# Graph attention layer: large and small tiles in turn, pairs of slots summed, ring of 26

## The chip, the cores and the metric

The kernel runs on one core of one Trainium2 chip, and nothing else runs on that core. The metric is the device time of one execution in microseconds (us). The engines are TensorE (PE, with its weight loads as PEld), VectorE (DVE), ScalarE (ACT), GpSimd (POOL) and SyncE (SP). They run their own instruction streams in order and meet at semaphores. Sixteen DMA engines move data between HBM and SBUF.

## The reference

The kernel computes one graph attention layer with a residual and a layer norm. There are N = 4096 nodes with 1024 features, in 16 heads of 64. `adj` is 4096 x 4096 with about 8 ones per row.

```
seq    = x @ W_seq                                    # 4096 x 1024
s1, s2 = per head: seq . a1, seq . a2
scores = leaky_relu(s1[i] + s2[j], 0.2), masked to the neighbours j of i
attn   = softmax(scores) over j
hidden = sum over j of attn[i, j] * seq[j]            # per head
z      = hidden @ W_out + b_out
out    = layernorm(x + elu(z))                        # eps 1e-5
```

## The kernel before, in words

Three stages run one after the other: `project_search_sort`, `hard_rows` and `gather_and_finish`. The change touches the last one alone. The first writes `seq` with its second score (a row of 1040 floats) to a scratch in HBM, and sorts the rows by their number of neighbours into 32 tiles of 128 rows. Tile 0 holds the rows with the most. Each tile has a fixed number of neighbour slots from `capacities`: 18, 14, 13, 12, three of 11, three of 10, four of 9, five of 8, four of 7, four of 6, three of 5 and two of 4, 271 in all.

`gather_and_finish` works through the 32 tiles in the order of `TILES`. Below, "tile i" is the i-th in that order, with K slots. The constants `..._LAG` say how many tiles later a step is placed in its engine's program.

- **POOL** issues one indirect DMA per slot: 128 rows of `seq_scratch` into a buffer of the ring `near` (line 1043, `neighbour`). Gather n waits until the slot n - RING has been read by PE (`unit_turned`). Between the gathers it issues `residual` (the rows of `x` into `y`, line 1050), `root` (the reciprocal square root of the variance, lines 1056 and 1060) and `store` (line 1064). Each of these has a place n in the list of gathers, and waits there in order.
- **DVE** computes the scores of the next tile (`scores`, from line 1100), which wait until all K slots of that tile have landed. It normalises the weights (`weights`), and multiplies each slot by its weight in place (`weigh`, line 1128). Between the slots it does `low` (line 1135: the low half of the hidden rows, PSUM less the rounded half), `add_positive` (1142), `add_negative` (1147), `norm` (1155, 1157) and `shift_by_mean` (1162).
- **PE** adds up the slots and turns them at once: `turn` (line 1217) multiplies each of 8 blocks of 128 x 128 with the identity and accumulates in PSUM (`accT`). This is one unit of work per slot. Between the units it does `project` of the tile two before (lines 1233 and 1239): per half of 512 columns a bias matmul and 24 matmuls (high by high and low by high parts, `hT_hi` with `w_hi` and `w_lo`, then `hT_lo` with `w_hi`).
- **ACT** takes the exponential of the scores (`exponent`, 1262), the high half of the hidden rows (`high`, 1269), reads z twice (`read`, 1276 and 1277: exponential and positive part) and scales the finished rows (`finish`, 1282). At the start it clears every ring buffer once (`clear`, 1257), because gathers leave masked rows unwritten. Gather n < RING waits for clear n.

Of the kernel before, what the change touches and what calls it, by code (L numbers as in the profile page):

```python
# [21 lines left out]
HARD = SLOTS + 1  # L22
UNIT = 16
MOST = 18
RING = 19
STAGE = 6


# [875 lines left out]
                        cp.then_inc(pair_copied, 1)  # L904


SUMS = 3
RESIDUAL_LAG = 1
SUM_LAG = 3
ROOT_LAG = 4  # L910
FINISH_LAG = 5
STORE_LAG = 6
ADD_SLOT = 3
LOW_SLOT = 3


def gather_and_finish(nc, x, stage, w_hi, w_lo, b_out, seq_d, rec_d, out, identf, N, D, NT, KT, ROW):
# [3 lines left out]
    DH = D // HEADS  # L921
    CH = D // 512
    CAPS = capacities(N, NT)
    TILES = [*range(NT - 2, -1, -1), NT - 1]
    COUNT = [CAPS[T] for T in TILES]
    SLOTS_ALL = sum(COUNT)
    OWNER = [(i, s) for i in range(NT) for s in range(COUNT[i])]
# [1 line left out]
    LAST = BASE[-1]  # L929
    PER = KT * 3  # L930
    Z_SCALE = 1.0 / (W_LIFT * H_LIFT)
    UNITS = [[(s,) for s in range(k)] for k in COUNT]
    FIRST_UNIT = [sum(len(u) for u in UNITS[:i]) for i in range(NT + 1)]
    TURNED_AT = {BASE[i] + s: FIRST_UNIT[i] + j + 1 for i in range(NT) for j, u in enumerate(UNITS[i]) for s in u}

    def ring(i, s):
        return (BASE[i] + s) % RING
# [10 lines left out]
    with ExitStack() as ctx:  # L948
# [6 lines left out]
        def sem(name):  # L955
            return ctx.enter_context(nc.semaphore(name))
# [13 lines left out]
        pos = sb("pos", [P, 2, D], F32)  # L970
# [11 lines left out]
        second_i = sb("second_i", [2, 1], I32)  # L982
        second = sb("second", [2, 1], F32)
        lift = sb("lift", [2, P], F16)

        weight_ps = ps("weight_ps", [P, 2, 512], F32)
        weight = weight_ps[:, :, 0:MOST * HEADS].rearrange("p b (k h) -> p b k h", h=HEADS)
# [15 lines left out]
        exp_ready = sem("exp_ready")  # L1003
        weight_ready = sem("weight_ready")
        weighted = sem("weighted")
        unit_turned = sem("unit_turned")
        hT_high = sem("hT_high")
        hT_low = sem("hT_low")
        z_done = sem("z_done")
        z_read = sem("z_read")  # L1010
# [15 lines left out]
        def _(pool):  # L1026
# [18 lines left out]
                                        bounds_check=2 * N - 1, oob_is_err=False).then_inc(near_in[n % RING], 16)  # L1045

            def residual(i):
                if i >= STAGE:
                    pool.wait_ge(out_stored[i % STAGE], 16 * (i // STAGE))
                pool.indirect_dma_start(y[:, i % STAGE, :], None, x, own_rows(i),  # L1050
                                        bounds_check=N - 1).then_inc(x_in[i % STAGE], 16)

            def root(i):
                q = i % 4
# [27 lines left out]
        def _(dve):  # L1082
# [41 lines left out]
            def weigh(i, s):  # L1124
                rows = near[:, ring(i, s), 0:D].rearrange("p (h d) -> p h d", h=HEADS)
                if s == 0:
# [1 line left out]
                dve.tensor_tensor(rows, rows,  # L1128
                                  weight[:, i % 2, s, :].rearrange("p (h o) -> p h o", o=1).broadcast_to([P, HEADS, DH]),
                                  ALU.mult).then_inc(weighted, 1)  # L1130

            def low(i):
                par = i % 2
                dve.wait_ge(hT_high, i + 1)
                dve.scalar_tensor_tensor(hT_lo[:, par, :, :], accT[:, par, :, :], H_LIFT, hT_hi[:, par, :, :],  # L1135
                                         ALU.mult, ALU.subtract).then_inc(hT_low, 1)

            def add_positive(i):
                par, yi = i % 2, y[:, i % STAGE, :]
                dve.wait_ge(z_read, 2 * CH * (i + 1))  # L1140
                dve.wait_ge(x_in[i % STAGE], 16 * (i // STAGE + 1))
                dve.tensor_tensor(yi, yi, pos[:, par, :], ALU.add).then_inc(y_step, 1)

            def add_negative(i):
                par, yi = i % 2, y[:, i % STAGE, :]
                dve.wait_ge(y_step, SUMS * i + 1)
                dve.scalar_tensor_tensor(yi, e[:, par, :], 1.0, yi, ALU.min, ALU.add).then_inc(y_step, 1)

            def norm(i):
# [13 lines left out]
                                         ALU.mult, ALU.mult).then_inc(y_ready, 1)  # L1163

            dve.wait_ge(const_made, 5)
            dve.tensor_copy(second[:, :], second_i[:, :])
# [5 lines left out]
            dve.wait_ge(mask_made, 2)  # L1172
# [5 lines left out]
            weights(0)  # L1178
            for i in range(NT):
                K = COUNT[i]  # L1180
                for s in range(K - 1):
                    weigh(i, s)
                    if s == min(LOW_SLOT, K - 2) and i >= 1:
                        low(i - 1)
                    if s == min(ADD_SLOT, K - 2) and i >= 3:
                        add_positive(i - 3)
                    if s == min(ADD_SLOT + 1, K - 2) and i >= SUM_LAG:
                        add_negative(i - SUM_LAG)
                    if s == min(ADD_SLOT + 2, K - 2):
                        if i >= SUM_LAG:  # L1190
                            norm(i - SUM_LAG)
                        if i >= SUM_LAG + 1:
                            shift_by_mean(i - SUM_LAG - 1)
                if i + 1 < NT:
                    scores(i + 1)
                    if i + 2 < NT:
                        offsets(i + 2)
                weigh(i, K - 1)
                if i + 1 < NT:
                    weights(i + 1)  # L1200
            low(NT - 1)
            for i in range(NT, NT + SUM_LAG):
                add_positive(i - 3)
                add_negative(i - SUM_LAG)
                norm(i - SUM_LAG)
                shift_by_mean(i - SUM_LAG - 1)
            shift_by_mean(NT - 1)

        @block.tensor
        def _(pe):  # L1210
            def turn(i, j):
                par, u = i % 2, UNITS[i][j]
                if j == 0 and i >= 2:
                    pe.wait_ge(hT_low, i - 1)
                pe.wait_ge(weighted, BASE[i] + u[0] + 1)
                for c in range(KT):
                    mm = pe.matmul(accT[:, par, c, :], near[:, ring(i, u[0]), c * P:(c + 1) * P], identf[:, :],  # L1217
                                   start=(j == 0 and c % 4 == 0), stop=(j == len(UNITS[i]) - 1), is_transpose=True,
                                   skip_group_check=True)
                mm.then_inc(unit_turned, 1)  # L1220

            def project(i, first, last):

                par = i % 2
                for m in range(first, last):
                    c, j = m // PER, m % PER
                    if j == 0:
# [25 lines left out]

        @block.scalar
        def _(act):
# [8 lines left out]
            def high(i):  # L1264
# [3 lines left out]
                    act.wait_ge(z_done, CH * (i - 1))  # L1268
                act.activation(hT_hi[:, par, :, :], accT[:, par, :, :], ACT.Copy, scale=H_LIFT).then_inc(hT_high, 1)  # L1269

            def read(i, c):
                act.wait_ge(z_done, CH * i + c + 1)
                par, positive = i % 2, pos[:, i % 2, c * 512:(c + 1) * 512]
                if i >= 2:
                    act.wait_ge(y_step, SUMS * (i - 2) + 2)
# [19 lines left out]
            for i in range(NT):  # L1295
                if i >= 1:
                    high(i - 1)
                if i >= 3:
                    read(i - 3, 1)
                if i >= FINISH_LAG:  # L1300
                    finish(i - FINISH_LAG)
                if i + 1 < NT:
# [32 lines left out]
```

## Time and profile before

| what | value |
|---|---|
| median of 3 runs | 1202.36 us (1200.74 to 1208.21) |
| profiled execution | 1198.79 us, span 1197.1 us |
| PE busy | 1050.0 us (88%) |
| PEld busy | 712.8 us (60%) |
| DVE busy | 907.4 us (76%) |
| ACT busy | 372.6 us (31%) |
| POOL busy | 736.2 us (62%) |
| last stage | from 530.7 us; gathers from 538.9 us; last instruction ends about 1187 us |

Times inside the trace are microseconds from the start of the span. The profiled execution took 1.7 us more than its span. In rows of waits, the engine named first stood idle until the one after the arrow released it. Busy time of matmuls overlaps, so their pace is read from starts, not from durations.

### The profile page before, as it was taken

Reading aid. Unit: us, or ns where it says so; the run is one execution under the profiler, and the core shown is the slowest. Engines: PE = TensorE matmul, PEld = TensorE weight load, DVE = VectorE, ACT = ScalarE, POOL = GpSimd, SP = SyncE. Lnnn points to the kernel's source line nnn. Section 1 sums busy time; section 2 is a strip of 40 time slices with the busy share of each in tenths; the row PEclk is TensorE's granted clock in tenths of the full one; section 3 lists DMA queues with packets and bytes.
Section 4 is the critical chain, followed back from the end, with each engine's and each line's share of the span. In section 5 each row is a group of like instructions: output and inputs, shape, how many; then the busy total and the mean of one; then the engine's idle time right before and its main releaser. Section 6 shows DMA issues by size and latency. Waiting matters only on the chain. (4 is left out here: it accounts for less than half of the span.)

```text
span 1197.1 us, 17610 instructions
## 1 busy us (share of the span) xinstructions
PE 1050.0 (88%) x6888; PEld 712.8 (60%) x6888; DVE 907.4 (76%) x1323; ACT 372.6 (31%) x443; POOL 736.2 (62%) x507
## 2 busy tenths in 40 slices
PE   4999998999997706953999999999999999997992
PEld 1566666666664505953566666666666677665740
DVE  6977767777779147926888888899999999987951
ACT  4155545565651120015122212212212121220122
POOL 7829979999980720007555666666676667665312
PEclk9999999999998956986999999999999999999996
DMA  8458998998999844818977888888899999986312
GB/s 351 154 176 316 356 410 291 333 341 327 332 315 306 257 151 148 281 38 323 324 220 233 267 261 265 293 283 285 298 303 312 313 319 335 323 302 227 97 36 88
DMA packets 100899, 316.93 MB, mean 265 GB/s; under 512 B 11063, under 2 KB 44855, under 8 KB 96724
## 3 DMA queue, kind: packets, MB, share of 16 engines
q0 software_dynamic: 49376, 171.59, 42.7%
q1 hardware_dynamic: 41652, 110.45, 27.3%
q10 hardware_dynamic: 9792, 33.82, 7.4%
q8 instruction: 52, 0.85, 0.3%
q14 instruction: 27, 0.22, 0.1%
HBM read 271.52 MB, written 51.97 MB: 270 GB/s over the span
## 5 line engine op out<-in xcount | busy, mean ns | idle before, releaser
L1043 POOL DMA_INDIRECT near<-seq_scratch,rec x271 | 280.5, 1035 | 191.1 <-PE accT L1217 134.8
L1217 PE MATMUL accT<-identf,near 128*128 128x128 f32 x2168 | 286.0, 276 | 44.0 <-DVE near L1128 43.7
L1128 DVE TENSOR_TENSOR near<-near,weight_ps 128x1024 f32<-128x1024 f32 x271 | 317.7, 1214 | 1.1
L1217 PEld LDWEIGHTS accT<-identf,near 128*128 128x128 f32 x2168 | 256.7, 143 | 98.8 <-DVE near L1128 49.4
L253 POOL TENSOR_TENSOR adj_in<-adj_in,number 128x4096 f32<-128x4096 f32 x32 | 283.2, 8894 | 29.6 <-DMA adj_in<-in_adj_dram 29.6
L529 PE MATMUL seq_ps<-w_hi,xT_hi 128*128 128x352 f16 (+1 forms) x736 | 229.8, 321 | 6.7 <-DVE w_lo L329 6.4
L529 PE MATMUL seq_ps<-w_lo,xT_hi 128*128 128x352 f16 (+1 forms) x736 | 229.7, 321 | 0.0
L1239 PE MATMUL z_ps<-w_out_hi,hT_hi 128*128 128x512 f16 x512 | 195.4, 382 | 0.0
L1239 PE MATMUL z_ps<-w_out_lo,hT_hi 128*128 128x512 f16 x512 | 194.6, 380 | 0.0
L356 DVE MAX8 cand<-adj_in 128x8 f32<-128x1024 f32 x128 | 147.3, 1213 | 21.9 <-POOL adj_in L253 21.6
L532 PE MATMUL seq_ps<-w_hi,xT_lo 128*128 128x352 f16 (+1 forms) x736 | 156.7, 320 | 0.0
L601 ACT ACTIVATE unused<-adj_in 128x4096 bf16<-128x4096 f32 x32 | 115.8, 3618 | 62.1 <-POOL adj_in L253 62.0
L1239 PE MATMUL z_ps<-w_out_hi,hT_lo 128*128 128x512 f16 x512 | 130.1, 379 | 0.0
L1262 ACT ACTIVATE weight_ps<-score 128x128 f32<-128x128 f32 (+11 forms) x32 | 9.2, 287 | 305.0 <-DVE score L1108 305.0
L529 PEld LDWEIGHTS seq_ps<-w_hi,xT_hi 128*128 128x128 f16 x736 | 72.5, 98 | 50.3 <-DVE w_lo L329 7.8
L532 PEld LDWEIGHTS seq_ps<-w_hi,xT_lo 128*128 128x128 f16 x736 | 72.3, 98 | 42.8 <-issue 1.0
L529 PEld LDWEIGHTS seq_ps<-w_lo,xT_hi 128*128 128x128 f16 x736 | 72.4, 98 | 40.7 <-issue 0.6
L337 DVE TENSOR_TENSOR xT_lo<-xT_ps,xT_hi 128x1024 f16<-128x1024 f32 x32 | 39.2, 1224 | 63.2 <-ACT xT_hi L595 62.9
L1269 ACT ACTIVATE hT_hi<-accT 128x1024 f16<-128x1024 f32 x32 | 32.8, 1024 | 158.3 <-PE accT L1217 158.3
L1239 PEld LDWEIGHTS z_ps<-w_out_hi,hT_hi 128*128 128x128 f16 x512 | 50.1, 98 | 51.9 <-issue 15.2
L1239 PEld LDWEIGHTS z_ps<-w_out_hi,hT_lo 128*128 128x128 f16 x512 | 50.1, 98 | 43.7
L1135 DVE SCALAR_TENSOR_TENSOR hT_lo<-accT,hT_hi 128x1024 f16<-128x1024 f32 x32 | 39.1, 1223 | 45.6 <-ACT hT_hi L1269 45.6
(185 smaller groups left out, 1099.4 us busy)
## 6 DMA issues: line engine op xcount, KB each, us to landing
adj_in<-in_adj_dram SPq DMA_DIRECT2D x32, 2048.0 KB, 9.3
seq_scratch<-blank SPq DMA_DIRECT2D x32, 520.0 KB, 11.9
xin<-in_x_dram ACTq DMA_DIRECT2D x32, 512.0 KB, 9.7
values<-seq_scratch SPq DMA_DIRECT2D x4, 4096.0 KB, 15.1
seq_scratch<-seq ACTq DMA_DIRECT2D x28, 520.0 KB, 8.7
near<-seq_scratch,rec POOLq DMA_INDIRECT x271, 5.6
stage<-in_L_gnn_W_seq_dram SPq DMA_DIRECT2D x8, 512.0 KB, 10.7
stage<-in_L_gnn_W_out_dram SPq DMA_DIRECT2D x1, 4096.0 KB, 22.7
```

The lines of the kernel that those rows point to most:

```text
L253: pool.tensor_tensor(adj_in[:, t % ADJS, :], adj_in[:, t % ADJS, :], number[:, :], ALU.mult).then_inc(is_numbered, 1)
L337: dve.tensor_tensor(xT_lo[:, buf, :, :].rearrange("p (b k) i -> p b k i", b=2), xT_ps[:, :, :, :], xT_hi[:, buf, :, :].rearrange("p (b k) ...
L356: mx = dve.max(cand[:, 0, 8 * q:8 * (q + 1)], adj_in[:, t % ADJS, q * QN:(q + 1) * QN])
L529: pe.matmul(seq_ps[:, par, c, 0:width], xT_hi[:, buf, k, :], part[:, k, c * width:(c + 1) * width], start=(k == 0 and part is w_hi), stop= ...
L532: mm = pe.matmul(seq_ps[:, par, c, 0:width], xT_lo[:, buf, k, :], w_hi[:, k, c * width:(c + 1) * width], start=False, stop=(k == KT - 1))
L601: act.activation(unused[:, :], adj_in[:, t % ADJS, :], ACT.Sign, accum_out=degree[:, t:t + 1]).then_inc(summed, 1)
L1043: pool.indirect_dma_start(near[:, n % RING, :], None, seq_d, bass.IndirectOffsetOnAxis(ap=rec[:, TILES[i], s:s + 1].bitcast(U32), axis=0), ...
L1128: dve.tensor_tensor(rows, rows, weight[:, i % 2, s, :].rearrange("p (h o) -> p h o", o=1).broadcast_to([P, HEADS, DH]), ALU.mult).then_inc ...
L1135: dve.scalar_tensor_tensor(hT_lo[:, par, :, :], accT[:, par, :, :], H_LIFT, hT_hi[:, par, :, :], ALU.mult, ALU.subtract).then_inc(hT_low, 1)
L1217: mm = pe.matmul(accT[:, par, c, :], near[:, ring(i, u[0]), c * P:(c + 1) * P], identf[:, :], start=(j == 0 and c % 4 == 0), stop=(j == le ...
L1239: mm = pe.matmul(z_ps[:, c, :], rows[:, par, k, :], part[:, k, c * 512:(c + 1) * 512], start=False, stop=(j == PER - 1))
L1269: act.activation(hT_hi[:, par, :, :], accT[:, par, :, :], ACT.Copy, scale=H_LIFT).then_inc(hT_high, 1)
```

## The change

It has six parts, all in the last stage.

1. **Order.** `TILES` was from few slots to many (4, 5, 5, 5, 6, ... 14, 18, 4). It becomes large and small in turn: 4, 5, 18, 5, 14, 5, 13, 6, 12, 6, 11, 6, 11, 6, 11, 7, 10, 7, 10, 7, 10, 7, 9, 8, 9, 8, 9, 8, 9, 8, 8, 4.
2. **Pairs.** DVE adds two weighted slots into one (`near` plus `near`), and PE turns the sum as one unit. Tiles of 6 to 10 slots have two pairs, those of 4, 5 and 11 to 14 have one, the tile of 18 has none: 51 pairs, 220 units in place of 271.
3. **Low half.** DVE's `low` goes. PE takes the rounded half away from `accT` by two matmuls with minus the identity (`take_high`), and ACT copies what is left (`low` on ACT).
4. **Residual.** `add_positive` goes. ACT writes the positive part straight into `y`, and the gather of `x` adds to it (`compute_op=ALU.add`). So that gather now waits for `z_read`, and it moves from lag 1 to lag 3; `SUM_LAG`, `ROOT_LAG`, `FINISH_LAG` and `STORE_LAG` grow by one.
5. **Scores.** `scores(i + 1)` moves from ahead of the last slot of tile i to slot `scores_at(i)`, which comes out at K - 3 for every tile.
6. **Ring.** 26 buffers in place of 19.

```
@@
-RING = 19
+RING = 26
@@
-SUMS = 3
-RESIDUAL_LAG = 1
-SUM_LAG = 3
-ROOT_LAG = 4
-FINISH_LAG = 5
-STORE_LAG = 6
+SUMS = 2
+RESIDUAL_LAG = 3
+SUM_LAG = 4
+ROOT_LAG = 5
+FINISH_LAG = 6
+STORE_LAG = 7
 ADD_SLOT = 3
-LOW_SLOT = 3
+def units(k):
+    pairs = min((k - 2) // 2, 2) if k <= 10 else int(k <= 14)
+    order = [(0,)]
+    for s in range(1, k):
+        if s > 2 * pairs:
+            order.append((s,))
+        if s % 2 and 1 < s <= 2 * pairs + 1:
+            order.append((s - 2, s - 1))
+    return order
@@
-    TILES = [*range(NT - 2, -1, -1), NT - 1]
+    TILES = [NT - 2, NT - 3, *(t for j in range(NT // 2 - 2) for t in (j, NT - 4 - j)), NT // 2 - 2, NT - 1]
@@
-    UNITS = [[(s,) for s in range(k)] for k in COUNT]
+    UNITS = [units(k) for k in COUNT]
+    def scores_at(i):
+        last = BASE[i + 1] + COUNT[i + 1] - 1 - RING
+        need = [max(u) + len(u) for u in UNITS[i][:max(TURNED_AT.get(last, 0) - FIRST_UNIT[i], 0)]]
+        place = max([COUNT[i] - 3, *need])
@@ POOL
             def residual(i):
-                if i >= STAGE:
-                    pool.wait_ge(out_stored[i % STAGE], 16 * (i // STAGE))
-                pool.indirect_dma_start(y[:, i % STAGE, :], None, x, own_rows(i),
-                                        bounds_check=N - 1).then_inc(x_in[i % STAGE], 16)
+                pool.wait_ge(z_read, 2 * CH * (i + 1))
+                pool.indirect_dma_start(y[:, i % STAGE, :], None, x, own_rows(i), bounds_check=N - 1,
+                                        compute_op=ALU.add).then_inc(x_in[i % STAGE], 16)
@@ DVE, in weigh(i, s)
+                if (s - 2, s - 1) in UNITS[i]:
+                    a, b = near[:, ring(i, s - 2), 0:D], near[:, ring(i, s - 1), 0:D]
+                    dve.wait_ge(weighted, BASE[i] + s)
+                    dve.tensor_tensor(a, a, b, ALU.add).then_inc(pair_added, 1)
-            def low(i):
...
-            def add_positive(i):
...
             def add_negative(i):
-                dve.wait_ge(y_step, SUMS * i + 1)
+                dve.wait_ge(x_in[i % STAGE], 16 * (i // STAGE + 1))
@@ DVE, loop over tiles
-                for s in range(K - 1):
+                for s in range(K):
+                    if i + 1 < NT and s == scores_at(i):
+                        scores(i + 1)
+                        if i + 2 < NT:
+                            offsets(i + 2)
                     weigh(i, s)
-                    if s == min(LOW_SLOT, K - 2) and i >= 1:
-                        low(i - 1)
-                    if s == min(ADD_SLOT, K - 2) and i >= 3:
-                        add_positive(i - 3)
@@ PE
+            def take_high(i):
+                par = i % 2
+                pe.wait_ge(hT_high, i + 1)
+                for c in range(0, KT, 4):
+                    mm = pe.matmul(accT[:, par, c:c + 4, :], minus[:, :], hT_hi[:, par, c:c + 4, :],
+                                   start=False, stop=True, skip_group_check=True)
+                mm.then_inc(high_taken, 1)
@@ PE, loop over units j of tile i
                     turn(i, j)
+                    if j == 1 and i >= 1:
+                        take_high(i - 1)
+            take_high(NT - 1)
             project(NT - 2, 0, ALL)
             project(NT - 1, 0, ALL)
@@ ACT
+            def low(i):
+                par = i % 2
+                act.wait_ge(high_taken, i + 1)
+                act.activation(hT_lo[:, par, :, :], accT[:, par, :, :], ACT.Copy, scale=H_LIFT).then_inc(hT_low, 1)
             def read(i, c):
-                par, positive = i % 2, pos[:, i % 2, c * 512:(c + 1) * 512]
+                par, positive = i % 2, y[:, i % STAGE, c * 512:(c + 1) * 512]
+                if i >= STAGE:
+                    act.wait_ge(out_stored[i % STAGE], 16 * (i // STAGE))
@@ ACT, loop over tiles
+                if i + 1 < NT:
+                    exponent(i + 1)
+                if i >= 1:
+                    low(i - 1)
+                if i >= 2:
+                    read(i - 2, 0)
                 if i >= FINISH_LAG:
                     finish(i - FINISH_LAG)
-                if i + 1 < NT:
-                    exponent(i + 1)
-                if i >= 2:
-                    read(i - 2, 0)
             high(NT - 1)
             read(NT - 3, 1)
+            low(NT - 1)
```

## Rows read from the trace of the kernel before

**Rows 1.** Windows of the last stage (us, busy by engine, PE clock, DMA share, GB/s).
```profile
568.97:1173.39 604.42, 593.20 (x3697) 391.11 (x3696) 519.22 (x719) 133.45 (x213) 358.16 (x365) 0.99 0.79 262
902.41:922.35 19.94, 19.94 (x131) 13.84 (x131) 18.56 (x26) 4.44 (x7) 13.89 (x14) 1.00 0.93 319
```

**Rows 2.** Waits between 569 and 1174 us (total us, times, longest).
```profile
POOL near L1043 <- PE accT L1217: 134.8, 122, 6.2
...
PE accT L1217 <- DVE near L1128: 11.1, 7, 6.5
```

**Rows 3.** Groups by line, 560 to 1197 us (busy us, mean ns, idle before).
```profile
L1128 DVE TENSOR_TENSOR near<-near,weight_ps 128x1024 f32<-128x1024 f32 x267 | 313.0, 1214 | 1.1
...
L1135 DVE SCALAR_TENSOR_TENSOR hT_lo<-accT,hT_hi 128x1024 f16<-128x1024 f32 x32 | 39.1, 1223 | 45.6 <-ACT hT_hi L1269 45.6
L1142 DVE TENSOR_TENSOR stage<-stage,pos 128x1024 f32<-128x1024 f32 x32 | 39.1, 1222 | 6.0 <-ACT pos L1277 6.0
...
L1269 ACT ACTIVATE hT_hi<-accT 128x1024 f16<-128x1024 f32 x31 | 31.7, 1024 | 158.3 <-PE accT L1217 158.3
```

**Rows 4.** Timeline of PE in a tile of 10 slots (start us, us).
```profile
902.41 0.39 PE L1233 MATMUL z_ps<-b_pair,lift 2*128 2x512 f16 x1
...
905.56 1.04 PE L1217 MATMUL accT<-identf,near 128*128 128x128 f32 x8
906.43 0.38 PE L1239 MATMUL z_ps<-w_out_lo,hT_hi 128*128 128x512 f16 x1
...
907.29 0.38 PE L1239 MATMUL z_ps<-w_out_lo,hT_hi 128*128 128x512 f16 x1
...
912.38 0.39 PE L1233 MATMUL z_ps<-b_pair,lift 2*128 2x512 f16 x1
```

**Rows 5.** Timeline of the start of the stage.
```profile
550.11 8.72 ACT L1257 ACTIVATE near<-zero 128x1040 f32<-128x1040 f32 x9
...
558.73 0.22 ACT L1262 ACTIVATE weight_ps<-score 128x80 f32<-128x80 f32 x1
...
566.57 1.05 POOL L1043 DMA_INDIRECT near<-seq_scratch,rec  x1 [0.30 <-issue]
...
568.97 0.39 PE L1233 MATMUL z_ps<-b_pair,lift 2*128 2x512 f16 x1
```

**Rows 6.** Timeline of DVE at the tile of 18 slots.
```profile
1101.04 0.53 DVE L1100 TENSOR_TENSOR score<-near,offset 128x272 f32<-128x272 f32 x2 [8.22 <-DMA near<-seq_scratch,rec]
...
1105.68 4.62 DVE L1128 TENSOR_TENSOR near<-near,weight_ps 128x1024 f32<-128x1024 f32 x4
```

**Rows 7.** Window just behind that wait, with columns as in rows 1.
```profile
1104.00:1108.00 4.00, 3.46 (x12) 2.22 (x13) 3.90 (x7) 2.12 (x5) 0.69 (x1) 0.50 0.00 0
```

**Rows 8.** DMA queue between 880 and 960 us: packets, MB, share of 16 engines.
```profile
q0 software_dynamic: 6987, 24.87, 91.1%
```

**Rows 9.** Line 1050 (the gather of x): from issue to landing.
```profile
DMA to landing us min/median/max: 4.5/6.0/6.9
```

**Rows 10.** Timeline: a gather beside a sum of two SBUF tiles.
```profile
1054.60 1.22 DVE L1147 SCALAR_TENSOR_TENSOR stage<-stage 128x1024 f32<-128x1024 f32 x1
...
1054.73 1.95 POOL L1043 DMA_INDIRECT near<-seq_scratch,rec  x1 [0.30 <-issue]
...
1056.99 0.99 POOL L1043 DMA_INDIRECT near<-seq_scratch,rec  x1 [0.30 <-issue]
```

**Rows 11.** Timeline of the end, behind the last matmul.
```profile
1174.40 2.37 ACT L1282 ACTIVATE stage<-stage,shift,rstd 128x1024 f32<-128x1024 f32 x2
...
1176.48 1.02 POOL L1064 DMA_INDIRECT out_dram<-stage,rec  x1 [31.70 <-ACT stage L1282]
...
1178.42 0.16 DVE L1162 SCALAR_TENSOR_TENSOR shift<-mv,rstd 128x1 f32<-128x1 f32 x1 [10.99 <-POOL rstd L1060]
...
1182.37 0.21 DVE L1157 BATCH_NORM_AGGREGATE mv<-stats 128x2 f32<-128x12 f32 x1
...
1186.05 0.99 POOL L1064 DMA_INDIRECT out_dram<-stage,rec  x1 [0.30 <-issue]
```

More of the change, by code:

```diff
@@ L931, in gather_and_finish @@
     Z_SCALE = 1.0 / (W_LIFT * H_LIFT)
-    UNITS = [[(s,) for s in range(k)] for k in COUNT]
+    UNITS = [units(k) for k in COUNT]
     FIRST_UNIT = [sum(len(u) for u in UNITS[:i]) for i in range(NT + 1)]
     TURNED_AT = {BASE[i] + s: FIRST_UNIT[i] + j + 1 for i in range(NT) for j, u in enumerate(UNITS[i]) for s in u}
+    PAIRS = [(i, u) for i in range(NT) for u in UNITS[i] if len(u) == 2]
+    def scores_at(i):
+        last = BASE[i + 1] + COUNT[i + 1] - 1 - RING
+        need = [max(u) + len(u) for u in UNITS[i][:max(TURNED_AT.get(last, 0) - FIRST_UNIT[i], 0)]]
+        place = max([COUNT[i] - 3, *need])
+        assert place < COUNT[i]
+        return place
     def ring(i, s):
@@ L969, in gather_and_finish @@
         e = flat[:, STAGE * D:(STAGE + 2) * D].rearrange("p (b d) -> p b d", b=2)
-        pos = sb("pos", [P, 2, D], F32)
         stats = sb("stats", [P, 2, CH, 6], F32)
@@ L984, in gather_and_finish @@
         lift = sb("lift", [2, P], F16)
+        minus = sb("minus", [P, P], F16)
         weight_ps = ps("weight_ps", [P, 2, 512], F32)
@@ L1005, in gather_and_finish @@
         weighted = sem("weighted")
+        pair_added = sem("pair_added")
         unit_turned = sem("unit_turned")
         hT_high = sem("hT_high")
+        high_taken = sem("high_taken")
         hT_low = sem("hT_low")
@@ L1165, in _ @@
             dve.wait_ge(const_made, 5)
+            dve.tensor_scalar(minus[:, :], identf[:, :], -1.0 / H_LIFT, None, ALU.mult).then_inc(mask_made, 1)
             dve.tensor_copy(second[:, :], second_i[:, :])
@@ L1171, in _ @@
             dve.tensor_scalar(b_in[:, :], b_in[:, :], B_LIFT, None, ALU.mult).then_inc(mask_made, 1)
-            dve.wait_ge(mask_made, 2)
+            dve.wait_ge(mask_made, 3)
             dve.scalar_tensor_tensor(b_pair[:, :], b_high[:, :], second[:, 0:1], b_in[:, :],
@@ L1194, in _ @@
                 if i + 1 < NT:
[L1195 to L1198, printed above, removed]
-                if i + 1 < NT:
                     weights(i + 1)
-            low(NT - 1)
             for i in range(NT, NT + SUM_LAG):
-                add_positive(i - 3)
                 add_negative(i - SUM_LAG)
@@ L1214, in turn @@
                     pe.wait_ge(hT_low, i - 1)
-                pe.wait_ge(weighted, BASE[i] + u[0] + 1)
+                if len(u) == 2:
+                    pe.wait_ge(pair_added, PAIRS.index((i, u)) + 1)
+                else:
+                    pe.wait_ge(weighted, BASE[i] + u[0] + 1)
                 for c in range(KT):
@@ L1269, in high @@
                 act.activation(hT_hi[:, par, :, :], accT[:, par, :, :], ACT.Copy, scale=H_LIFT).then_inc(hT_high, 1)
+            def low(i):
+                par = i % 2
+                act.wait_ge(high_taken, i + 1)
+                act.activation(hT_lo[:, par, :, :], accT[:, par, :, :], ACT.Copy, scale=H_LIFT).then_inc(hT_low, 1)
             def read(i, c):
                 act.wait_ge(z_done, CH * i + c + 1)
-                par, positive = i % 2, pos[:, i % 2, c * 512:(c + 1) * 512]
+                par, positive = i % 2, y[:, i % STAGE, c * 512:(c + 1) * 512]
                 if i >= 2:
-                    act.wait_ge(y_step, SUMS * (i - 2) + 2)
+                    act.wait_ge(y_step, SUMS * (i - 2) + 1)
+                if i >= STAGE:
+                    act.wait_ge(out_stored[i % STAGE], 16 * (i // STAGE))
                 act.activation(e[:, par, c * 512:(c + 1) * 512], z_ps[:, c, :], ACT.Exp, scale=Z_SCALE).then_inc(z_read, 1)
@@ L1299, in _ @@
                     read(i - 3, 1)
+                if i + 1 < NT:
[4 more added lines that the diff above has]
+                    read(i - 2, 0)
                 if i >= FINISH_LAG:
                     finish(i - FINISH_LAG)
-                if i + 1 < NT:
-                    exponent(i + 1)
-                if i >= 2:
-                    read(i - 2, 0)
             high(NT - 1)
             read(NT - 3, 1)
+            low(NT - 1)
             read(NT - 2, 0)
```

8 lines of the change are left out of this document (removed).

## The prediction, made before the changed kernel was run

> **What bounds the kernel now.** The chain of waits ends in the last store and says little, so I read by stretches. Only the last stage changes, so its time is the whole question. The windows show PE busy for 593.2 of the 604.4 us between its first projection and its last matmul, and DVE for 519.2, ACT for 133 and POOL for 358 [rows 1]. In a tile of 10 slots PE has no gap at all in 19.94 us while DVE is busy for 18.56 and the DMA engines for 0.93 of it [rows 1]. The waits say the same: PE waited for weighted slots for 11.1 us in all, while POOL waited for PE for 134.8 [rows 2] and DVE for the high half for 45.6 [rows 3]. So PE sets the pace, DVE and DMA are close behind it, and a gain has to come out of PE's own work, without a start or an end that grows.
>
> PE's prices are read from starts. A projection matmul comes every 0.215 us (four from 906.43 to 907.29), and a unit of turning takes 0.87 (905.56 to 906.43). Half a tile of 10 takes 9.97 (902.41 to 912.38): 24 matmuls are 5.16, five units 4.35, so the bias costs 0.46 [rows 4]. A tile costs PE 2 x (5.16 + 0.46) = 11.24 us plus 0.87 per unit. For 32 projections and the 262 units behind the first two tiles that is 360 + 228 = 588 us. The window has 593.2 [rows 1]. The 5.6 left over I put down to the clock, which is granted at half speed (0.50, the 1.2 GHz level) in the 4 us behind the 8.22 us wait for the tile of 18 [rows 6, 7].
>
> **Part by part.** All terms are for the time from PE's first projection on.
>
> Pairs on PE: 51 units go, of which two lie in the first two tiles, ahead of the window. 49 x 0.87 = **-42.6 us**. This is on the path, since PE has no gaps.
>
> Pairs on DVE: 51 sums of two SBUF tiles at 1.22, the price of line 1142, are +62. `low` and `add_positive` take away 39.1 + 39.1 [rows 3]. DVE comes to about 519 - 16 = 503 us against PE's 569 (below), so it stays hidden on average. Tile by tile: DVE spends 313.0 / 267 = 1.17 us per slot [rows 3]. In the busy window it has 519.2, less 262 x 1.17 less 78 for the two removed steps, over 30 tiles: 4.5 us of other work per tile. I take 5.2, because the first and last tiles lack some of it. A tile of 10 then needs 11.7 + 2.4 + 5.2 = 19.3 on DVE and 11.24 + 8 x 0.87 + 0.5 = 18.7 on PE. A tile of 7 needs 15.8 and 16.1, a tile of 11 needs 19.3 and 20.4. So in the second half of the stage the two engines are level, in the first DVE gains a lead. I charge **+5** for small waits, between 0 and about the 11.1 us of before [rows 2].
>
> `take_high`: two matmuls of 512 columns per tile. The trace has none that subtracts. The lower bound is two projection matmuls, 0.43, the upper a unit of turning, 0.87 [rows 4]. It is nearest to the projection matmul, so I take 0.5 with the change of weights: 31 x 0.5 = **+15.5** (13.3 to 27). Its wait for `high` is covered within the loop: it stands behind two units and their projection matmuls, some 4 us, and `high` takes 1.02 [rows 3]. Behind the last tile nothing covers it: **+1.5** (1.02, two hand-overs and its own run).
>
> `low` on ACT is 32 x 1.02 [rows 3] on an engine that is busy for 133 of 604 us: nothing. Its order matters more, as it stands behind `exponent(i + 1)`, which waits for the scores. The scores move forward by two slots, so the exponential is there before PE needs the low half. If DVE lost its lead, PE would stand at the first unit of the next tile, which would wait for DVE anyway.
>
> Order: before, the tile of 18 came last but one and PE waited for its gathers. All waits of PE and the slow clock behind them go: -11.2 (604.4 - 593.2) and -5.6, **-16.8**. But the tile of 18 is now the third. Its scores need gather n = 26. POOL issues one every 1.30 us here, and n = 21 starts at 566.57 [rows 5], so n = 26 starts at 573.1. It lands some 6.5 us later, by line 1050's median of 6.0 and maximum of 6.9 [rows 9]: 579.6. From there to the second weighted slot DVE took 4.64 us for this very tile (1101.04 to 1105.68) [rows 6], with one slot of the earlier tile between. Now three slots and one pair sum stand there, three steps more at 1.17: 587.7, and the first slot itself takes it to 589. PE has done the bias and two matmuls (0.9) by then, so its first projection counts as begun at 588.1 and not at 568.97 [rows 5]: **+19.1**. The restart at half clock costs another **+2** (4 us at half speed, as in rows 7).
>
> Ring: seven more clears at 0.97 (8.72 for nine) delay the exponential of the second tile from 558.73 to 565.6 [rows 5]. That holds DVE for 7 us, which the wait for gather 26 would cost anyway: nothing on top, and +7 if that wait were shorter. Later the longer ring lets gathers run further ahead.
>
> Residual: it waits for `read(i, 1)`. That ends about 2.4 us behind the last unit of tile i + 2 (`high` 1.02, two reads of 0.6), while POOL gets there only behind the first unit of tile i + 3 and one gather, 3 to 4 us. So nothing queues behind it in the loop. `add_negative(i)` waits for its landing, but a full tile lies between.
>
> POOL: a gather beside a sum of two SBUF tiles takes 1.95 in place of 0.99 [rows 10]. There were 64 such sums, there will be 83: at most 19 x 0.96 = 18 us more, against 134.8 us of POOL's waits for PE. Nothing.
>
> DMA: the queue moves 24.87 MB in 0.911 of 80 us, 341 GB/s [rows 8], so a residual of 0.52 MB is 1.54 us of all engines. The total from 568.97 on is 0.79 x 604 = 477 us [rows 1]. An adding transfer isn't in the trace. Lower bound of its extra: 0. Upper bound: it fills all engines for its whole 6.0 us to landing [rows 9], 4.5 more each, 143 in all. PE needs some 30 us behind the last landing (the last tile's units and two projections), so DMA decides only from 569 + 477 + x + 30 above PE's end at 1157, that is x = 81, 2.5 us per residual. I take a value below that, so **0**. The Trainium skill's "Collectives: The Full Stack" (The bandwidth ceiling) says that an adding transfer is slower since it reads two sources, which doubles the reads. By it x is about 49 and the sum stays, though with DMA near its limit.
>
> End: behind the last matmul before, ACT reads, finishes one tile (2.37 for two) and POOL stores it at +3.1 us; the variance root behind that store frees DVE at +5.0, the last norm is done at +9.2, the last store starts at +12.7 [rows 11]. After the change the order on POOL is store 26, root 28, residual 30, store 27, root 29, residual 31, and each store waits for a `finish` that comes behind the last read. That puts residual 30 at +5.2 and residual 31 at +8.7, which lands at about +14.7 [rows 9]. Sum and norm take 2.8 to +17.5, root, shift, `finish` and the store ahead put the last store at +21. **+8.3**, with 6 and 11 as ends.
>
> **Sum**: -42.6 + 5 + 15.5 + 1.5 - 16.8 + 19.1 + 2 + 8.3 = **-8.0 us**. On the profiled execution (1198.79) that is 1190.8; on the median of the runs, 3.6 us higher, **1194.4**. With every unknown at its good end it is -17 (take_high at 0.43, no waits, +6 at the end), 1185. With take_high at 0.75 and the start 4 us worse it is +4, 1207.
>
> **Rivals.** A difference under 1% (12 us) can't be told from none.
>
> *DMA becomes the bound* (slower). The place is the gather of x that adds, the point of decision 2.5 us extra per residual. For it: the DMA share is already 0.93 in a tile of 10. Against it: a tile pair takes 17 slots in 35 us, no denser than the 10 slots in 19.94 that PE ran through without a gap. At 3.1 us extra (x = 99) PE ends 18 us later than forecast, 1212; at 4.5 it is +62, 1256. I put it at 1225.
>
> *Start and end cost less than worked out* (faster): the gathers of the tile of 18 are partly masked and land sooner, the end overlaps. Then most of 42.6 + 16.8 - 17 stays: 1183.
>
> *The pairs don't relieve the stage*: DVE loses its lead, because `add_negative` waits for the residual or `shift_by_mean` for the root, and PE waits some 20 us instead of 5: 1209. For it: DVE is level with PE in the second half. Against: the ring of 26.
>
> **Numbers.** Chances: forecast 0.55 (own range 1185 to 1207), DMA 0.20, cheap start and end 0.17, DVE 0.08. Range 1183 to 1220: it leaves out the dearer part of the DMA case and half of the cheap case. Faster by over 1%: 0.17 and 0.14 of the forecast, 0.31. Slower: 0.19 of DMA, 0.05 of DVE and 0.03 of the forecast, 0.27. Within 1%: 0.42.
>
> **What would show it.** PE's units fall to 220 x 8 matmuls and still start 0.87 apart from what follows. PE's first projection runs at 588 and its last matmul ends near 1157. The last store starts 21 us behind that. DMA's share in the middle is under 1.0, and adding gathers land within 7 us. A wait of DVE at line 1147's successor for a DMA, or PE waiting for DVE by more than 15 us behind the first tiles, would make the prediction wrong.

## The result, and the profile after

The changed kernel takes 1183.99 us (median of 4 runs, 1181.81 to 1185.55), against 1201.57 for the kernel before. The ratio is 0.984, with a 95% interval of 0.980 to 0.988 (the two medians alone give 0.985). That is 17.6 us less. The forecast was 8.0 us less, so the direction held and the size did not: the gain is more than twice what I forecast. The time lies inside the range, close to its lower end of 1183.

The profiled execution took 1185.55 us with a span of 1183.8. Windows of the changed kernel (us, busy by engine, PE clock, DMA share, GB/s); the first runs from PE's first projection to its last matmul, as the first of [rows 1] does for before:

```profile
592.37:1151.78 559.41, 558.29 (x3367) 350.76 (x3366) 496.76 (x695) 162.05 (x243) 373.15 (x352) 1.00 0.84 272
...
900.00:1000.00 100.00, 100.00 (x603) 62.61 (x602) 96.83 (x139) 29.49 (x44) 78.54 (x74) 1.00 0.95 315
```

That stretch is 45.0 us shorter (604.42 to 559.41), and PE has no gap in it but 1.1 us, its wait for the high half of the last tile. DVE is at 97% in the middle, DMA at 0.95. Waits in it that bear on the forecast (total, times, longest):

```profile
DVE stage L1162 <- DMA stage<-in_x_dram,rec: 19.7, 6, 7.9
DVE shift L1177 <- POOL rstd L1083: 12.9, 15, 3.7
DVE score L1123 <- DMA near<-seq_scratch,rec: 8.4, 5, 3.5
...
PE accT L1239 <- ACT hT_hi L1293: 1.1, 1, 1.1
```

DVE does wait for the adding gather and for the root, as the third rival had it, but it waits out of its lead: no row has PE waiting for a weighted slot. The start, by its timeline:

```profile
543.39 1.44 POOL L1067 DMA_INDIRECT near<-seq_scratch,rec  x1 [8.14 <-DMA rec<-record_scratch]
...
578.11 0.99 POOL L1067 DMA_INDIRECT near<-seq_scratch,rec  x1 [0.30 <-issue]
...
581.88 0.53 DVE L1123 TENSOR_TENSOR score<-near,offset 128x272 f32<-128x272 f32 x2 [8.55 <-DMA near<-seq_scratch,rec]
...
586.53 1.97 PE L1229 MATMUL accT<-identf,near 128*128 128x128 f32 x8 [12.31 <-DVE near L1151]
...
589.93 10.27 DVE L1151 TENSOR_TENSOR near<-near,weight_ps 128x1024 f32<-128x1024 f32 x9
...
592.37 0.39 PE L1254 MATMUL z_ps<-b_pair,lift 2*128 2x512 f16 x1
...
593.13 1.04 PE L1229 MATMUL accT<-identf,near 128*128 128x128 f32 x8
```

The first projection comes 49.0 us behind the first gather. In the kernel before it was 30.1: the first gather began at 538.86 there, the first projection at 568.97 [rows 5]. The first gather itself is 4.5 us later than before, in stages that are the same code. In the experiments below it begins anywhere from 539.1 (no pairs) to 545.9 (the end), so this is scatter of the execution and not the change. The row at 578.11 is gather 26, the last of the tile of 18. The row at 589.93 begins with the first weighted slot of that tile, and the row at 593.13 is PE turning it. The window behind the restart shows the clock at its 1.2 GHz level, then at full speed:

```profile
586.00:590.00 4.00, 3.47 (x15) 2.94 (x15) 3.90 (x7) 0.61 (x1) 0.00 (x0) 0.50 0.48 173
590.00:592.00 2.00, 2.00 (x11) 2.00 (x11) 2.00 (x2) 0.41 (x1) 0.17 (x1) 0.51 0.00 0
592.00:594.00 2.00, 2.00 (x15) 1.40 (x14) 2.00 (x3) 1.02 (x1) 1.70 (x2) 1.00 0.28 44
```

The end, by its timeline, to be read against [rows 11]:

```profile
1152.79 2.37 ACT L1313 ACTIVATE stage<-stage,shift,rstd 128x1024 f32<-128x1024 f32 x2
...
1154.87 1.06 POOL L1087 DMA_INDIRECT out_dram<-stage,rec  x1 [22.75 <-ACT stage L1313]
...
1157.00 1.60 POOL L1073 DMA_INDIRECT stage<-in_x_dram,rec  x1 [0.20 <-issue]
...
1158.91 1.06 POOL L1087 DMA_INDIRECT out_dram<-stage,rec  x1 [0.30 <-issue]
...
1161.74 1.61 POOL L1073 DMA_INDIRECT stage<-in_x_dram,rec  x1 [0.91 <-issue]
...
1169.16 1.23 DVE L1162 SCALAR_TENSOR_TENSOR stage<-stage 128x1024 f32<-128x1024 f32 x1 [2.73 <-DMA stage<-in_x_dram,rec]
...
1175.45 0.97 POOL L1087 DMA_INDIRECT out_dram<-stage,rec  x1 [0.30 <-issue]
```

Store, gather of x, store, gather of x: the order on POOL's queue is the one worked out. The span ends 32.0 us behind the last matmul (1151.78), before it was 23.7 (1173.39 to 1197.1).

### The profile page after: what moved, and what is told of

It reads as the page before. It is cut to its first block and busy times, and to the rows that moved or that the text cites. A ratio compares the mean times of both kernels' runs of the same rounds, so it can differ in the third digit from the quotient of the medians.

```text
span 1183.8 us, 16914 instructions
## 1 busy us (share of the span) xinstructions
PE 1018.5 (86%) x6544; PEld 674.5 (57%) x6544; DVE 892.6 (75%) x1308; ACT 410.3 (35%) x482; POOL 766.1 (65%) x507
## 5 line engine op out<-in xcount | busy, mean ns | idle before, releaser
L1067 POOL DMA_INDIRECT near<-seq_scratch,rec x271 | 295.9, 1092 | 130.7 <-issue 65.7
L1229 PE MATMUL accT<-identf,near 128*128 128x128 f32 x1760 | 233.7, 277 | 49.8 <-DVE near L1151 49.8
L1229 PEld LDWEIGHTS accT<-identf,near 128*128 128x128 f32 x1760 | 210.8, 144 | 92.6 <-DVE near L1151 51.1
L1260 PE MATMUL z_ps<-w_out_hi,hT_lo 128*128 128x512 f16 x512 | 126.8, 379 | 0.0
L337 DVE TENSOR_TENSOR xT_lo<-xT_ps,xT_hi 128x1024 f16<-128x1024 f32 x32 | 39.2, 1224 | 65.8 <-ACT xT_hi L595 65.4
L1260 PEld LDWEIGHTS z_ps<-w_out_hi,hT_hi 128*128 128x128 f16 x512 | 49.9, 98 | 56.3 <-issue 14.5
L1087 POOL DMA_INDIRECT out_dram<-stage,rec x32 | 44.3, 1384 | 54.5 <-ACT stage L1313 46.6
L1260 PEld LDWEIGHTS z_ps<-w_out_lo,hT_hi 128*128 128x128 f16 x512 | 50.1, 98 | 42.5
## 6 DMA issues: line engine op xcount, KB each, us to landing
values<-seq_scratch SPq DMA_DIRECT2D x4, 4096.0 KB, 15.1
```

Source lines behind the costliest of these rows:

```text
L337: dve.tensor_tensor(xT_lo[:, buf, :, :].rearrange("p (b k) i -> p b k i", b=2), xT_ps[:, :, :, :], xT_hi[:, buf, :, :].rearrange("p (b k) ...
L1067: pool.indirect_dma_start(near[:, n % RING, :], None, seq_d, bass.IndirectOffsetOnAxis(ap=rec[:, TILES[i], s:s + 1].bitcast(U32), axis=0), ...
L1087: pool.indirect_dma_start(out, own_rows(i), y[:, i % STAGE, :], None, bounds_check=N - 1).then_inc(out_stored[i % STAGE], 16)
```

## The experiments

All times are medians; the changed kernel stands at 1183.99. The experiments came in three sets of four, and each set has its own runs of the kernel before: 1203.60 us (7 runs) for the first, 1203.02 (9 runs) for the second, 1202.71 (17 runs, 1199.47 to 1206.98) for the third. Ratios are to these. The changed kernel had 1201.57 beside it. So 2 or 3 us between kernels of different sets are not much more than the sets differ by, and where that matters the traces are compared: the start (first gather to first projection), the stretch (first projection to last matmul) and the end (last matmul to the end of the span). In the changed kernel these are 49.0, 559.4 and 32.0 us.

**Old order of tiles.** The changed kernel with

```
-    TILES = [NT - 2, NT - 3, *(t for j in range(NT // 2 - 2) for t in (j, NT - 4 - j)), NT // 2 - 2, NT - 1]
+    TILES = [*range(NT - 2, -1, -1), NT - 1]
```

> The changed kernel with the old order of tiles (few slots to many), all else kept. Theory A (the order only moves a loss from the end to the start: it costs 19 us at the start and saves the 11 us wait and 6 us of slow clock at the tile of 18): 1178 to 1187 us, beside 1184 for the changed kernel, with PE's first projection some 19 us earlier after the stage's first gather. Theory B (mixing large and small tiles is what made PE run without gaps): PE waits for DVE by 30 us or more in the large tiles at the end, 1195 us or more.

1180.44 us (ratio to before 0.9802, 0.9778 to 0.9826). That is inside the time of theory A and far from B. The median is 3.5 us under the changed kernel's, but the two intervals overlap. The traces say more: the new order doesn't pay. PE waits for DVE once from the first projection on, and the stretch takes 565.25 us:

```profile
PE accT L1229 <- DVE near L1151: 3.9, 1, 3.9
```
```profile
583.07:1148.32 565.25, 560.19 (x3367) 351.90 (x3366) 498.85 (x699) 161.66 (x243) 381.45 (x355) 1.00 0.84 273
```

The first projection comes 38.8 us behind the first gather (544.29 to 583.07). So the new order costs 10.2 us at the start and gives back 5.8 in the stretch. Both parts of theory A missed in size, which had 19 and 17. At the start, something else than the tile of 18 holds the first projection for 8.7 us (38.8 less 30.1); the clears were the candidate. In the stretch, most of the 17 us had already gone by other parts of the change. Whether by the ring or by the pairs, no run shows.

**Low half on DVE.** The changed kernel without `take_high` on PE and `low` on ACT, and with DVE's old `low(i - 1)` behind slot 3.

> The changed kernel with the low half made by DVE again, as before the change: no take_high on PE, no low on ACT. Theory A (PE's work alone counts): 31 x 0.43 us = 13 us less, 1171 us. Theory B (DVE is 97% busy in the second half, so 1.2 us more per tile of some 17.5 us makes it the bound there): 1186 to 1194 us, with PE waiting for weighted slots by 15 us or more.

1190.40 us, 6.4 more. Theory B. PE waits in 18 places, and a window of the second half in which it had no gap now has 6.6 us of them (columns as above), beside a DVE at 98%:

```profile
PE accT L1238 <- DVE near L1151: 17.4, 18, 1.8
```
```profile
900.00:1000.00 100.00, 93.43 (x553) 56.75 (x552) 98.01 (x132) 24.29 (x38) 75.80 (x70) 1.00 0.93 301
```

So 13 us of PE's time bought 39 us of DVE's (32 x 1.22), and at 97% DVE had no room for those.

**No pairs.** The changed kernel with `UNITS = [[(s,) for s in range(k)] for k in COUNT]`.

> The changed kernel with every slot turned alone: 271 units on PE, no pair sums on DVE. Theory A (PE without gaps pays 0.87 us per unit): 51 x 0.87 = 44 us more, 1224 to 1231 us. Theory B (the stage is limited by DVE or DMA as much as by PE): less than 25 us more, under 1209.

1223.16 us, 39.2 more; the expectation asked for 40 to 47, so it is missed by a hair. PE's busy time between first projection and last matmul rises by 42.8:

```profile
585.69:1187.90 602.21, 601.09 (x3759) 395.53 (x3758) 444.33 (x647) 163.80 (x243) 340.29 (x350) 1.00 0.82 252
```

That is 49 units of 0.87 in the window, the price of [rows 4]. The start is 2.4 us shorter (46.6) and the end 1.2 (30.8), which leaves the 39.2. DVE's 52 us less buy nothing in the stretch.

**Pairs alone on the kernel before.** The kernel before with `units(k)`, the pair sum in `weigh` and the wait for it in `turn`.

> The kernel before with the 51 pair sums alone (old order, ring of 19, low and add_positive still on DVE). Theory A (PE's work alone counts): 43 us less than before, 1159 us. Theory B (the pairs need the room that the other parts make on DVE: 519 us + 62 us of sums comes to 581 of 604, more than PE's 561): DVE becomes the bound, 1190 to 1200 us, PE waiting for DVE by 20 to 40 us.

1220.74 us, 17 us slower than the kernel before beside it (ratio 1.0136, 1.0109 to 1.0164). The mechanism is that of theory B, the size is not: I had expected a small gain. The windows are the stretch and a part of its middle:

```profile
574.71:1196.16 621.45, 567.97 (x3305) 347.62 (x3304) 572.38 (x768) 133.23 (x213) 400.83 (x365) 0.98 0.76 254
...
800.00:900.00 100.00, 90.22 (x521) 54.74 (x519) 98.60 (x134) 22.09 (x35) 74.40 (x65) 0.97 0.86 280
```
```profile
PE accT L1240 <- DVE near L1144: 52.9, 43, 6.4
```

PE has 53 us of gaps and some slow clock behind them (0.98 on average). DVE is busy for 572 of 621 us; of the other 49, 33 are waits for gathers (17.5) and for ACT (9.2 and 6.0). A bound from busy time alone (581) was 40 us short. In the middle DVE is at 99% and PE at 90%, so there DVE is the bound: the largest single gain of the change is a loss without the other parts. Which of them it needs is shown in part only. This kernel lacks the relief of DVE, but also the longer ring. Putting `low` alone back on DVE cost 6.4 us with the ring of 26, and four buffers less cost 25 (below). The pairs with the ring of 26 on the kernel before were not run.

**Plain gather of x.** The changed kernel without `compute_op=ALU.add`.

> The changed kernel with the gather of x as a plain one: it overwrites the positive part in y instead of adding to it, so that part is missing from the output. Theory A (what the adding costs in the DMA engines is hidden, PE has no gaps): 1181 to 1185 us, at most the end shorter by 1 or 2 us where landings of x are on the path. Theory B (the adding transfer holds up the gathers): 10 us less or more, under 1174 us. The landing time of line 1073 against the changed kernel's tells what the adding costs by itself.

1181.61 us, 2.4 less, with an interval of the ratio (0.9802 to 0.9845) that overlaps the changed kernel's. The traces show where the difference lies. The stretch is the same to 0.01 us, and the end is 28.5 us against 32.0: the cost of adding is hidden but for the end.

```profile
592.48:1151.90 559.42, 558.30 (x3367) 351.01 (x3366) 496.26 (x695) 162.30 (x243) 353.21 (x352) 1.00 0.78 272
```

What the adding costs by itself shows in the landing times of line 1073, first of the changed kernel, then of this one:

```profile
DMA to landing us min/median/max: 6.2/7.3/8.5
```
```profile
DMA to landing us min/median/max: 4.2/5.8/7.2
```

and in the DMA queue between 700 and 1000 us, with 17 gathers of x in each:

```profile
q0 software_dynamic: 25646, 92.21, 94.1%
```
```profile
q0 software_dynamic: 25645, 92.23, 87.8%
```

0.063 of 300 us over 17 transfers is 1.1 us of all engines for each, on top of the 1.54 us it takes to move. POOL also needs 1.57 us in place of 1.02 to issue one (medians). In the kernel before, the plain gather of x had another place in the queue and took POOL 1.74, so the change as a whole doesn't make this issue longer.

**The end.** The changed kernel with the stores of tiles 26 and 27 behind the gathers of x of tiles 30 and 31:

```
+                    late = NT - 6 <= i < NT - 3
-                    if n == RING + BASE[i + STORE_LAG] - 1:
+                    if n == RING + (BASE[NT - 4 + STORE_LAG] if late else BASE[i + STORE_LAG]) - 1:
                         store(i)
```

> The changed kernel with one move on POOL at the end: the stores of tiles 26 and 27 come behind the gathers of x of tiles 30 and 31, not ahead of them. Theory A (the 8.3 us longer end is the queue on POOL: residual 31 goes from 8.7 us behind the last matmul to about 1.5): 6 to 8 us less, 1176 to 1178 us. Theory B (the end is long by the landing of the adding gather and the norm behind it, the queue hides in it): under 2 us less.

1174.94 us, 9.0 less, one more than expected. The last gather of x is issued 1.9 us behind the last matmul (1155.48), and the last store at 1169.94, 14.5 behind it. In the changed kernel these were 10.0 and 23.7. The whole end takes 22.8 us in place of 32.0. The row of that last gather of x:

```profile
1157.40 1.59 POOL L1073 DMA_INDIRECT stage<-in_x_dram,rec  x1 [8.72 <-ACT stage L1309]
```

**The start.** The changed kernel with the tile of 18 as the fifth:

```
+    TILES = [NT - 2, NT - 3, NT - 4, NT - 5, *(t for j in range(NT // 2 - 4) for t in (j, NT - 6 - j)),
+             NT // 2 - 4, NT // 2 - 3, NT // 2 - 2, NT - 1]
```

> The changed kernel with the tile of 18 slots as the fifth, not the third: 4, 5, 5, 5, 18, 6, 14, 6, 13 and so on. Theory A (PE's first projection is late by 19 us because the scores of the third tile wait for gather 26): PE's first projection returns to 30 us behind the stage's first gather (49 us in the changed kernel), 15 to 20 us less, 1164 to 1169 us. Theory B (the loss at the start is taken back later, since the ring is full by then and the small tiles then lack gathers): under 8 us less, 1176 us or more.

1174.53 us, 9.5 less, between the two theories. PE's first projection is 38.4 us behind the first gather (582.76 less 544.34), not 30. What stands ahead of it now shows in ACT's timeline:

```profile
555.49 15.43 ACT L1282 ACTIVATE near<-zero 128x1040 f32<-128x1040 f32 x16
570.83 0.22 ACT L1287 ACTIVATE weight_ps<-score 128x80 f32<-128x80 f32 x1
```

Sixteen clears stand ahead of the second tile's exponential, where the kernel before had nine [rows 5].

**Start and end together.**

> Both moves together, of the order at the start and of the stores at the end. Theory A (two losses in different places, they add up): 22 to 27 us less than the changed kernel, 1157 to 1162 us. Theory B (one hides the other): no more than the better of the two alone, about 1165 us.

1165.52 us, 18.5 less: 9.5 and 9.0, they add up as theory A says. The number is under its 22 to 27 because the start gave 9.5. It happens to be the 1165 of theory B, but B wanted no more than the better of the two alone, and that is 1174.53.

**Clears spread.** Both moves, and

```
-            clear(0)
-            clear(1)
-            clear(2)
+            for r in range(6):
+                clear(r)
             act.wait_ge(bias_in, 16)
...
-            for r in range(3, 10):
+            for r in range(6, 17):
                 clear(r)
             exponent(0)
-            for r in range(10, RING):
+            for r in range(17, RING):
```

> The kernel with both moves (start and end), and the 26 clears of ring buffers spread so that ACT makes 17 of them ahead of the first exponential, in time in which it waited (6 before the bias, 11 behind it), and 9 behind it as in the kernel before. Theory A (the other 8 us of PE's late first projection, 39 us behind the first gather against 30 in the kernel before, are the seven more clears ahead of the second tile's exponential): PE's first projection at 31 to 33 us behind the first gather, 6 to 8 us less than with both moves, 1158 to 1160 us. Theory B (it is the pair sum and the moved scores in the first two tiles): under 2 us less, 1164 to 1166 us.

1163.51 us. The first projection moves from 39.2 to 33.7 us behind the first gather, but the median falls by 2.0 only, and the intervals overlap (0.9645 to 0.9692 and 0.9672 to 0.9716). Theory A has neither its 31 to 33 nor its 6 to 8 us, and B's under 2 is just missed. That the clears hold the first projection is shown by its 5.5 us. What they are worth in the whole time is not settled better than 0 to 5 us. The other 3.6 us of the start (33.7 against 30.1) are not explained by this run; leaving out the pairs made the changed kernel's start 2.4 us shorter. This is the fastest kernel of the study, 39 us (3.3%) under the kernel before.

**Ring of 22.** Both moves, `RING = 22`.

> The kernel with both moves, and a ring of 22 in place of 26, clears as in the changed kernel. Theory A (in the middle PE is the bound and the ring is longer than it needs): four clears less at the start, 3 to 4 us less than with both moves, 1161 to 1163 us. Theory B (the level engines need the longer ring): PE waits for weighted slots by 10 us or more, 1170 us or more.

1190.52 us, 25 more than with 26. Theory B, and by far more than its threshold. The stretch takes 585.4 us, against 559.8 with start and end moved and 26 buffers. Waits in it:

```profile
DVE score L1125 <- DMA near<-seq_scratch,rec: 49.7, 10, 13.6
...
PE accT L1231 <- DVE near L1153: 8.6, 5, 5.9
PE accT L1231 <- DVE near L1159: 8.1, 4, 4.0
```

DVE waits 50 us for gathers, loses its lead, and PE stands for 17 us and runs slow behind that.

**Order alone on the kernel before.** `TILES` of the change, nothing else.

> The kernel before with the new order of tiles alone, ring of 19. Theory A (the order only moves a loss, and gather 26 now also waits for a slot of the second tile because of the shorter ring): 3 to 12 us more than before, 1206 to 1215 us. Theory B (mixing pays by itself): 10 us less or more, under 1193 us.

1200.65 us (ratio 0.9975, 0.9961 to 0.9989): 2 us less, where I expected 3 to 12 more. Neither theory has its time. Theory A's two halves are there: the first projection is 45.2 us behind the first gather (+15.1), and from then on PE has no gap and a full clock in 589.1 us against 604.4 (-15.3). They cancel more closely than I had priced.

```profile
587.35:1176.44 589.09, 589.09 (x3697) 390.34 (x3696) 517.85 (x720) 133.06 (x213) 354.99 (x360) 1.00 0.78 264
```

**Old order, end and clears mended.**

> The changed kernel with the old order of tiles, the stores moved at the end and the clears spread. Theory A (losses add up): from 1180 of the old order alone less 7 to 8 for the end and 7 for the clears, 1164 to 1168 us, so 5 to 8 us slower than the new start with both, since PE still waits for the tile of 18. Theory B (the order makes no difference once start and end are mended): within 2 us of it.

1167.87 us, 4.4 more than the new start with both: under the 5 to 8 of theory A and over the 2 of B, and the intervals just overlap (0.9680 to 0.9727 and 0.9645 to 0.9692). The traces side with A. The stretch takes 565.4 us against 560.7, with one wait of PE for DVE of 4.0 at the tile of 18; start and end are the same within 0.5 us. So with start and end mended, an order that keeps the tile of 18 away from both ends is worth some 4 us.

## Why the prediction was wrong

Each term of the sum, with what the two traces give for it. Times are taken from the stage's first gather on, which leaves out the 4.5 us by which that gather began later in the profiled execution.

| term | forecast | measured | from |
|---|---|---|---|
| pairs, PE | -42.6 | -42.8 | busy PE with and without pairs |
| waits of PE for DVE | +5 | 0 | window 592 to 1152 |
| `take_high`, loop | +15.5 | +13.3 | 0.43 each, below |
| `take_high`, last tile | +1.5 | +1.1 | its wait |
| waits and slow clock of before | -16.8 | -16.8 | their absence |
| slow clock at the restart | +2 | +2.0 | 593.13 less 591.15 |
| first projection later | +19.1 | +16.9 | 49.0 less 30.1, less the 2.0 |
| end longer | +8.3 | +8.3 | 32.0 less 23.7 |
| sum | -8.0 | -17.8 | -45.0, +18.9, +8.3 |

The measured terms add up to -18.0, which is the -17.8 of the last row to 0.2. The spans, with the late start of the stage taken off, differ by 13.3 + 4.5 = 17.8. The difference in the medians is -17.6; that it is so near is in part luck, as the four runs of the kernel before alone spread over 7.5 us.

The waits and the slow clock of before are gone, but the prediction gave that to the order alone. In the kernel before the order is worth 15.3 us of the stretch, in the changed kernel 5.8: the other parts take the rest by themselves.

Where it failed: **four terms, all off on one side**. They are the waits of PE (5 us), the landing of gather 26 in the term of the start (2.2), `take_high` (2.2) and its last wait (0.4), 9.8 together. They turned a gain of 17.6 into 8.

- *Waits of PE, +5.* The step was right to call the engines level: DVE is at 97% and waits 42 us itself in that stretch. It was wrong to charge for it, as DVE has a lead that these waits don't use up. The lead is the time from the end of the DVE instruction that makes a unit ready to PE's start on it, here taken from the trace for all units. DVE makes the slots of the tile of 18 ready from 591.15 to 611.72, while PE starts on them from 593.13 to 618.75, so the lead grows from 2.0 to 7.0 us there. It reaches 12.3 us in the tiles behind and is never under 2.4 again. The ring bounds it: with start and end moved and 26 buffers it falls to 0.1 us (PE takes the unit as soon as it is ready) in one tile behind the first two, with 22 in eight, and the charge is not 5 but some 25 us.
- *Start, 19.1 for 16.9.* Gather 26 was issued 34.7 us behind the first (34.2 forecast), but it landed by 581.88, after 3.8 us and not 6.5. I had taken its landing from the gathers of x [rows 9]. DVE's steps from there to the first weighted slot took 9.3 (9.4 forecast).
- *The start's other half, the slow clock, was right at +2.* The clock is at its lower level from 586 to 592, while PE turns the last units of the second tile. It is back at full speed for the first projection (592.37), but PE gets to the first slot of the tile of 18 at 593.13, and DVE had that ready at 591.15. So start and slow clock together were forecast at 21.1 and measured at 18.9. That the 18.9 looks like the 19.1 is chance.
- *`take_high`, 0.5 for 0.43.* Two halves of one tile in the changed kernel, one with it and one without, take 7.78 and 7.35 us:

```profile
802.50 0.39 PE L1254 MATMUL z_ps<-b_pair,lift 2*128 2x512 f16 x1
...
809.75 0.59 PE L1239 MATMUL accT<-hT_hi,minus 128*128 128x512 f16 x2
810.28 0.39 PE L1254 MATMUL z_ps<-b_pair,lift 2*128 2x512 f16 x1
...
817.63 0.39 PE L1254 MATMUL z_ps<-b_pair,lift 2*128 2x512 f16 x1
```

The change of weights that I had added 0.07 for costs nothing. The lower bound was the price.

What held: PE's unit at 0.87, the slow clock, and the end in its number. The end came out at 8.3 by luck, as two deviations cancel. The last gather of x is issued 10.0 us behind the last matmul (8.7 forecast), lands after some 7.4 (6.0) and the last store starts at 23.7 (21). But the span ends 8.4 us behind that store, where it was 11.1 before [rows 11]. I had taken that piece as fixed. The end experiment shows the mechanism itself: POOL's order alone is worth 9.0 us.

The seven more clears cost nothing on top while the tile of 18 is third, as worked out: DVE still waits 8.55 us for gather 26 (the row at 581.88). As soon as it isn't, they hold the first projection for 5.5 us (39.2 to 33.7), which the forecast had named as +7.

The rivals: DMA as the bound did not come. An adding gather costs 1.1 us of all engines more, under the 2.5 at which it would decide. The Trainium skill's "Collectives: The Full Stack" (The bandwidth ceiling) says that an add needs two source reads, which makes a ReduceScatter half as fast as an AllGather. Here the gather takes 2.6 us of the engines against 1.54, 1.7 times, and the measurement decides. The third rival's waits came (19.7 us for x, 12.9 for the root) and stayed off the path. Of the cheap start and end, only the sooner landing of the tile of 18 came, 2.2 us at the start. Its number, 1183, is nearly the measured one by chance, out of other terms.

The range was right to reach down to 1183, and the chance of 0.31 for faster by over 1% was too low: the waits and `take_high` were charged over their lower ends, while nothing in the trace showed a cost there.

## What to carry to other kernels

A charge for "small waits" between level engines should come from a lead worked out (what the feeding engine gains in the large tiles, against the ring that bounds it), or be left at zero with its upper end in the range. A landing time should come from the same kind of gather in the same stretch. Several cautious charges of one sign make a forecast of the wrong size. Work moved off the bounding engine pays only where the next engine has room for it: the same 51 sums were worth -39 us in the changed kernel, and +17 on the kernel before, which has neither the low half and the residual off DVE nor the long ring. When lags grow or an order is changed, write out the queue behind the last work and in front of the first: here the two places, a line or two of code each, held 18.5 us.

## What the runs showed of the hardware

An indirect gather that adds lands after 7.3 us in place of 5.8, takes 1.57 us of POOL in place of 1.02 to issue, and some 1.1 us more of all 16 engines for 0.52 MB. A matmul that follows units of turning, with other weights, costs its 0.215 us and nothing measurable for the change. Taking 4 of 26 buffers away cost 25 us where DVE stood at 97% and DMA at 0.95.
